# The experts' up products with the weights held and the tokens passing

## The chip, the core and the metric

The program runs on one core of one Trainium2 chip. The metric is the device time of one execution in microseconds (us). The five engines work side by side and are tied together by semaphores: TensorE (PE: matrix products; its weight loads, PEld, are a track of their own), VectorE (DVE), ScalarE (ACT), GpSimd (POOL, which here issues indirect DMAs, "scatters") and SyncE (SP, which issues plain DMAs).

## What is computed

A token stage, a linear attention with residual, and a feed-forward block of experts with residual, over 16 sequences of 193 rows of 128 numbers. The change touches the last block alone:

```python
shared = jax.nn.silu(xt @ sw1) * (xt @ sw3) @ sw2
scores = xt @ gate_w.T
_, idx = jax.lax.top_k(scores + biases, K)          # K = 2 of E = 8 experts
...
h = jax.nn.silu(jnp.einsum('td,edh->eth', xt, w1)) * jnp.einsum('td,edh->eth', xt, w3)
y = jnp.einsum('eth,ehd->etd', h, w2)
...
out = jnp.einsum('te,etd->td', comb, y) + shared
```

Here DIM is 128 and HID is 256. All inputs are float32.

## The kernel before

The program is written out engine by engine, with hand-set semaphores, in a fixed order on each engine. Eight groups of two sequences go through tokens and attention; their rows, normalised, are then scattered by GpSimd into a buffer in DRAM (`xs_dram`, line 812, 50 indirect DMAs), sorted by expert. Each expert's rows fill whole tiles of 128 rows; at most 56 tiles (TILES) are needed, and a table (`tab`) computed on the chip tells for each tile where its rows begin and which expert's weights it takes.

The expert stage runs over these 56 tiles. Each engine has a step function, called once a tile by `expert_steps`, and in one step it serves several tiles at different stations. For one tile, in order:

- SyncE loads its 128 rows into one of U = 8 buffers `xs` (line 428).
- TensorE transposes them (line 1605, `transposed`) into a PSUM bank.
- VectorE copies them out in two parts (lines 1236 and 1238, `untransposed`): `xsT_h`, rounded to a shorter float format (fp32r), and `xsT_l`, the remainder.
- TensorE multiplies (line 1616, `up`): the token columns are the weights in the array (128x128), the expert's w1 and w3 pass (512 columns), three times: high by high, high by low, low by high. The expert's place among the weights comes from a register.
- ScalarE takes the silu of the first half (line 735, `gate`), VectorE multiplies it by the second half (line 1249, `gated`). VectorE also copies the rows' destinations (`goal`, line 1245).
- TensorE transposes the product in two halves (line 1625, `hidden`), ScalarE copies it out (line 742, `turned`).
- TensorE multiplies by the expert's w2 (line 1636, `down`), in full float32; ScalarE copies the result out (line 749, `result`).
- GpSimd scatters the 128 result rows to `y_dram` (line 823).

TensorE's step t does `up` of tile t-2, `transposed` of tile t, `hidden` of tile t-3 and `down` of tile t-4. ScalarE's does `gate`, `turned` and `result` of three tiles in a row; VectorE's does `untransposed` of tile t and `gated` of tile t-2. Two slots (SLOTS) of every buffer alternate.

The experts' w1 and w3 also have to be split into a rounded part and a remainder before the stage: `round_w13` on ScalarE (line 601, 8 copies of 128x512, into the space of the patches, `xp_both`) and `remainder_w13` on VectorE (line 1114, 8 subtractions in place). They are put between the last group's attention, the shared expert's products (`shared_up`, `shared_silu`, `shared_mul`, `shared_down`, `shared_add`) and the choice of experts. TensorE waits for all eight remainders (`wl_done`) before the stage.

After the stage SyncE loads the scattered results back, VectorE and ScalarE weigh and add them, and the output is stored.

## Time and profile before

| | us |
|---|---|
| median of 3 runs | 275.21 (274.82 to 276.51) |
| profiled execution | 274.03 |
| its span, first to last instruction | 272.2 |
| PE busy, share of the span | 234.1 (86%) |
| DVE busy | 189.0 (69%) |
| ACT busy | 152.3 (56%) |
| POOL busy | 114.2 (42%) |
| mean granted TensorE clock | 0.982 of full speed |

Times in the trace count from the span's start. A row of the timeline has start and duration in us, engine, line and operation, what it writes and reads, the count of merged instructions, and in brackets the engine's idle time before it and who ended it. PE's ends are modelled, so overlapping PE rows are no contradiction: the distance between starts tells the pace. A float32 product stands as two instructions (each also with a weight load).

### The profile page before, as it was taken

To read this page: it belongs to the slowest core of one execution; us is meant where nothing else is said; L and a number is where in the kernel's file an instruction comes from. 1 tells how busy PE (TensorE), PEld (TensorE's weight loads), DVE (VectorE), ACT (ScalarE), POOL (GpSimd) and SP (SyncE) were. 2 spreads that over 40 slices of the span, in tenths; PEclk is the share of its full clock that TensorE was granted. 3 is DMA by queue.
4 is the path that set the end of the run, shared out by engine and by line. 5 is a ranking of instruction groups with operands and counts; after the bars stand their busy time and mean duration, and the time that the engine had idled before them with its cause. 6 is when DMAs were issued, how large, how long until landed. Compare 5 with 4: busy or idle time off the path is not lost.

```text
span 272.2 us, 5578 instructions
## 1 busy us (share of the span) xinstructions
PE 234.1 (86%) x1483; PEld 189.9 (70%) x1483; DVE 189.0 (69%) x739; ACT 152.3 (56%) x438; POOL 114.2 (42%) x121
## 2 busy tenths in 40 slices
PE   3898989998999898698897979899988899999840
PEld 2868778878878787565564558687776787877630
DVE  3538799969797969779758587465464566555792
ACT  3055676847575858659643166465455565555290
POOL 1400000546464646306457305556555565656500
PEclk9999999999999999979999999999999999999995
DMA  6999950424152010001014032232222222329556
GB/s 210 365 357 342 343 197 4 170 68 174 61 163 84 22 41 29 29 2 40 30 49 115 27 79 77 72 89 74 69 72 74 77 75 75 89 70 260 154 140 184
DMA packets 31565, 31.68 MB, mean 116 GB/s; under 512 B 4338, under 2 KB 27419, under 8 KB 30768
## 3 DMA queue, kind: packets, MB, share of 16 engines
q1 hardware_dynamic: 27240, 24.57, 30.5%
q0 software_dynamic: 3392, 6.36, 7.0%
q10 hardware_dynamic: 904, 0.41, 0.6%
q8 instruction: 13, 0.21, 0.3%
q14 instruction: 16, 0.13, 0.2%
HBM read 22.80 MB, written 9.03 MB: 117 GB/s over the span
## 4 chain that ended last, share of the span: by engine, by line
PE 55%; DVE 25%; issue 6%; ACT 6%; another core or an unknown queue 3%; DMA 2%; SPq 0%; DVEq 0%
PE bank L1616 12%; PE bank L1636 8%; PE bank L1625 5%; PE bank L1329 3%; PE bank L1605 3%; PE bank L1351 3%; PE bank L1535 3%; PE bank L1523 2%; PE bank L1520 2%; DVE hrow L1267 2%; DVE st L841 2%; PE bank L1412 2%; DMA xp_both<-in_patches 2%; DVE att L884 2%
## 5 line engine op out<-in xcount | busy, mean ns | idle before, releaser
L812 POOL DMA_INDIRECT xs_dram<-xd,pos_i x50 | 55.1, 1102 | 78.8 <-DVE pos_i L1001 66.0
L823 POOL DMA_INDIRECT y_dram<-att,goal x56 | 55.2, 985 | 49.2 <-ACT att L749 37.2
L1329 PE MATMUL bank<-wt,xp_both 128*128 128x128 f32 x288 | 40.6, 295 | 5.6 <-DMA xp_both<-in_patches 5.6
L1329 PEld LDWEIGHTS bank<-wt,xp_both 128*128 128x128 f32 x288 | 38.2, 207 | 7.0 <-DMA xp_both<-in_patches 5.9
L1236 DVE CAST xsT_h<-bank 128x128 fp32r<-128x128 f32 x56 | 16.3, 291 | 34.9 <-PE bank L1605 25.3
L1636 PE MATMUL bank<-w_sb,att 128*128 x224 | 36.2, 284 | 0.9 <-issue 0.5
L735 ACT ACTIVATE att<-bank 128x256 f32<-128x256 f32 x56 | 21.7, 388 | 22.2 <-PE bank L1616 13.7
L1636 PEld LDWEIGHTS bank<-w_sb,att 128*128 128x128 f32 x224 | 29.3, 191 | 2.8 <-issue 1.3
L1616 PE MATMUL bank<-xp_both,xsT_h 128*128 x56 | 26.8, 478 | 0.8 <-DVE xsT_l L1238 0.8
L742 ACT COPY att<-bank 128x256 f32<-128x256 f32 x56 | 20.9, 373 | 11.6 <-PE bank L1625 8.8
L1625 PE MATMUL bank<-cst,att 128*128 128x128 f32 x112 | 22.5, 282 | 5.5 <-DVE att L1249 5.4
L1249 DVE TENSOR_TENSOR att<-att,bank 128x256 f32<-128x256 f32 x56 | 23.1, 412 | 1.7 <-ACT att L735 1.7
L1625 PEld LDWEIGHTS bank<-cst,att 128*128 128x128 f32 x112 | 12.9, 140 | 14.6 <-DVE att L1249 10.6
L1616 PE MATMUL bank<-xp_both,xsT_l 128*128 x56 | 22.1, 395 | 0.0
L1616 PE MATMUL bank<-w,xsT_h 128*128 x56 | 21.9, 392 | 0.0
L749 ACT COPY att<-bank 128x128 f32<-128x128 f32 x56 | 15.0, 270 | 10.3 <-PE bank L1636 8.0
L1238 DVE TENSOR_TENSOR xsT_l<-bank,xsT_h 128x128 fp32r<-128x128 f32 x56 | 16.3, 292 | 1.9
L659 ACT ACTIVATE sh_s<-bank 128x384 f32<-128x384 f32 (+1 forms) x18 | 7.8, 454 | 17.3 <-PE bank L1523 14.5
L1520 PE MATMUL bank<-x2T,sw 128*128 128x384 f32 (+1 forms) x36 | 14.7, 490 | 1.3 <-DVE sh_h L1099 0.6
L1605 PE MATMUL bank<-cst,xs_all 128*128 128x128 f32 x56 | 15.1, 272 | 0.7 <-issue 0.7
L1535 PEld LDWEIGHTS bank<-sw_sb,sh_h 128*128 128x128 f32 (+1 forms) x88 | 10.3, 187 | 7.7 <-issue 5.2
L1535 PE MATMUL bank<-sw_sb,sh_h 128*128 128x128 f32 (+1 forms) x88 | 11.6, 280 | 4.7 <-DVE sh_h L1099 2.5
(210 smaller groups left out, 496.1 us busy)
## 6 DMA issues: line engine op xcount, KB each, us to landing
xp_both<-in_patches SPq DMA_DIRECT2D x6, 1152.0 KB
xs_all<-xs_dram SPq DMA_DIRECT2D x56, 64.5 KB
xd<-y_dram SPq DMA_DIRECT2D x8, 384.0 KB, 5.4
w<-in_w SPq DMA_DIRECT2D x2, 1024.0 KB, 10.9
y_dram<-att,goal POOLq DMA_INDIRECT x56
xs_dram<-xd,pos_i POOLq DMA_INDIRECT x50
xp_both<-in_patches SPq DMA_DIRECT2D x1, 768.0 KB, 5.5
hrow<-in_txt SPq DMA_DIRECT2D x2, 384.0 KB, 7.0
```

Of the source, the lines that this page charges most:

```text
L735: A(hs[q][:], bank[2 + q][:, 0:HID], ACT.Silu).then_inc(silu_done[at], 1)
L742: nc.scalar.copy(hmT[q][:], bank[4 + q][:, 0:HID].rearrange("p (m t) -> p m t", m=2)).then_inc(hmT_done[at], 1)
L812: nc.gpsimd.indirect_dma_start(out=xs_dram[:, :], out_offset=bass.IndirectOffsetOnAxis(ap=pos_i[0:rows, j, k:k + 1], axis=0), in_=xd[0:row ...
L823: nc.gpsimd.indirect_dma_start(out=y_dram[:, :], out_offset=bass.IndirectOffsetOnAxis(ap=goal[u][:, 0:1].bitcast(I32), axis=0), in_=ys[u][ ...
L1249: V.tensor_tensor(hm[q][:], hs[q][:], bank[2 + q][:, HID:2 * HID], ALU.mult).then_inc(hm_done[at], 1)
L1329: M(ps[:, 0:D], xp[p][:, k, :], wt[:, k, :], start=(k == 0), stop=False)
L1520: M(bank[second][:, 0:n], sw13[:, HID + P * m:HID + P * m + P], x, start=True, stop=True)
L1535: last = M(bank[3][0:rows, D * t:D * t + D], hidden_of(c, m)[:, P * t:P * t + rows], sw2_sb[:, m, :], start=(m == 0), stop=(m == 1))
L1605: T(bank[q][:, 0:P], xs[u][:, 0:D], ident).then_inc(tx_done[slot(u, 0)], 1)
L1616: last = M(bank[2 + q][:, 0:2 * HID], x[q][:], w[:, bass.ds(first * 2, 2 * HID)], start=(i == 0), stop=(i == 2))
L1625: last = T(bank[4 + q][:, P * m:P * m + P], hm[q][:, P * m:P * m + P], ident)
L1636: last = M(bank[6 + q][:, 0:D], hmT[q][:, m, :], w[:, bass.ds(first + m * D, D)], start=(m == 0), stop=(m == 1))
```

## The change

Nothing is split any more. The split copies of the weights and their 16 instructions ahead of the stage go. For each tile ScalarE copies w1 of its expert (`copy_w1`, 128x256) and VectorE copies w3 (`copy_w3`, 128x256) to one of two fixed places in the old space of the patches, `w13_at`; each reads the expert's offset from a register of its own, eight loaded at a time. `untransposed` is a single full copy. `up` then takes the copied weights, in four pieces of 128 columns, as the weights in the array, and lets the 128 token columns pass, in full float32. The result comes out turned: hidden units on the partitions, tokens along the columns. So the gate product needs no transposes, `hidden` and `turned` go, and `down` takes the gate product as it is. TensorE's step becomes `up` of tile t-2, `transposed` of tile t and `down` of tile t-3, ScalarE's `gate` of tile t, `result` of tile t-1 and `copy_w1` of tile t+2, VectorE's `untransposed` of tile t, `gated` of tile t-2 and `copy_w3` of tile t.

```diff
-        xsT_h = [sb(f"xsT_h{u}", [P, P], F32R) for u in range(2)]
-        xsT_l = [sb(f"xsT_l{u}", [P, P], F32R) for u in range(2)]
+        xsT = [sb(f"xsT{u}", [P, P]) for u in range(2)]
         w13_flat = w13[:].rearrange("p e h -> p (e h)")
-        w13_l = w13_flat.bitcast(F32R)
-        w13_h = xp_both[:].rearrange("p i k t -> p (i k t)")[:, 0:E * 2 * HID].bitcast(F32R)
+        w13_at = [xp_both[:].rearrange("p i k t -> p (i k t)")[:, u * 2 * HID:(u + 1) * 2 * HID] for u in range(2)]
...
-            def round_w13(e):
-
-                part = slice(e * 2 * HID, (e + 1) * 2 * HID)
-                nc.scalar.copy(w13_h[:, part], w13_flat[:, part]).then_inc(wh_done, 1)
...
-            def turned(n, u):
-                at, q = slot(u, 1), (u - 1) % 2
-
-                act.wait_ge(th_done[at], turns(n, u, 1))
-                after(act, dn_done[slot(u, 3)], turns(n, u, 3))
-                nc.scalar.copy(hmT[q][:], bank[4 + q][:, 0:HID].rearrange("p (m t) -> p m t", m=2)).then_inc(hmT_done[at], 1)
+            w_regs = [[act.alloc_register(f"act_at_{k}_{u}") for u in range(U)] for k in range(2)]
+
+            def copy_w1(n, u):
+                at = slot(u, 0)
+                if u == 0:
+                    act.reg_load(w_regs[n % 2], tab_e[0:1, U * n:U * n + U])
+                first = act.snap(w_regs[n % 2][u], min_val=0, max_val=(E - 1) * 2 * D)
+
+                after(act, up_done[at], turns(n, u, 2))
+                nc.scalar.copy(w13_at[at][:, 0:HID], w13_flat[:, bass.ds(first * 2, HID)]).then_inc(w1_copied[at], 1)
...
             def act_step(n, u):
                 if exists(n, u, 0):
                     gate(n, u)
                 if exists(n, u, 1):
-                    turned(n, u)
-                if exists(n, u, 2):
                     result(n, u)
-
-            expert_steps(act, act_step, 2)
+                if exists(n, u, -2):
+                    copy_w1((U * n + u + 2) // U, (u + 2) % U)
+
+            act.wait_ge(tab_done, 1)
+            copy_w1(0, 0)
+            copy_w1(0, 1)
+            expert_steps(act, act_step, 1)
...
-            def remainder_w13(e):
-
-                dve.wait_ge(wh_done, e + 1)
-                part = slice(e * 2 * HID, (e + 1) * 2 * HID)
-                V.tensor_tensor(w13_l[:, part], w13_flat[:, part], w13_h[:, part], ALU.subtract).then_inc(wl_done, 1)
...
+            def copy_w3(n, u):
+                at = slot(u, 0)
+                if u == 0:
+                    dve.reg_load(w_regs[n % 2], tab_e[0:1, U * n:U * n + U])
+                first = dve.snap(w_regs[n % 2][u], min_val=0, max_val=(E - 1) * 2 * D)
+
+                after(dve, up_done[at], turns(n, u, 2))
+                V.tensor_copy(w13_at[at][:, HID:2 * HID], w13_flat[:, bass.ds(first * 2 + HID, HID)]).then_inc(w3_copied[at], 1)
...
-                V.tensor_copy(xsT_h[q][:], bank[q][:, 0:P]).then_inc(xh_done, 1)
-                dve.wait_ge(xh_done, U * n + u + 1)
-                V.tensor_tensor(xsT_l[q][:], bank[q][:, 0:P], xsT_h[q][:], ALU.subtract
-                                ).then_inc(xsT_done[slot(u, 0)], 1)
+                V.tensor_copy(xsT[at][:], bank[at][:, 0:P]).then_inc(xsT_done[at], 1)
...
                 pe.wait_ge(xsT_done[at], turns(n, u, 2))
+                pe.wait_ge(w1_copied[at], turns(n, u, 2))
+                pe.wait_ge(w3_copied[at], turns(n, u, 2))
...
-                terms = [(xsT_h, w13_h), (xsT_h, w13_l), (xsT_l, w13_h)]
-                for i, (x, w) in enumerate(terms):
-                    last = M(bank[2 + q][:, 0:2 * HID], x[q][:], w[:, bass.ds(first * 2, 2 * HID)],
-                             start=(i == 0), stop=(i == 2))
+                for k in range(2 * HID // P):
+                    last = M(bank[2 + at][:, P * k:P * k + P], w13_at[at][:, P * k:P * k + P], xsT[at][:], start=True, stop=True)
                 last.then_inc(up_done[at], 1)
...
-                    last = M(bank[6 + q][:, 0:D], hmT[q][:, m, :], w[:, bass.ds(first + m * D, D)],
+                    last = M(bank[6 + at][:, 0:D], hm[at][:, P * m:P * m + P], w[:, bass.ds(first + m * D, D)],
                              start=(m == 0), stop=(m == 1))
```

In TensorE's program a steady step of the expert stage read like this before (the last word of a row is what it waits for; `ISA` and `REGISTER_ALU` compute addresses from registers; `bank` is PSUM, `att` the gate product and its turned copy, `cst` the identity, and `xp_both` the rounded weights):

```order
L1616 ISA [waits xsT_done0]
L1616 MATMUL bank2<-xp_both,xsT_h0 128x512
L1616 REGISTER_ALU
L1616 MATMUL bank2<-w13,xsT_h0 128x512
L1616 MATMUL bank2<-xp_both,xsT_l0 128x512
L1605 MATMUL bank0<-cst,xs_all 128x128 [waits xs_loaded6]
L1625 MATMUL bank5<-cst,att 128x128 [waits hm_done1]
L1625 MATMUL bank5<-cst,att 128x128
L1636 ISA [waits ys_done0,hmT_done0]
L1636 MATMUL bank6<-w2_sb,att 128x128
L1636 ISA
L1636 MATMUL bank6<-w2_sb,att 128x128
```

The same step now (the lines have new numbers: 1605 is now the up product, 1594 the transpose of the rows, 1616 the down product; `xp_both` now holds the copied weights):

```order
L1605 MATMUL bank2<-xsT0,xp_both 128x128 [waits w3_copied0,w1_copied0,xsT_done0]
L1605 MATMUL bank2<-xsT0,xp_both 128x128 x3
L1594 MATMUL bank0<-cst,xs_all 128x128 [waits xs_loaded4]
L1616 ISA [waits hm_done1]
L1616 MATMUL bank7<-w2_sb,att 128x128
L1616 ISA
L1616 MATMUL bank7<-w2_sb,att 128x128
```

The two transposes (1625) are gone, the wait for the gate product (`hm_done`) has moved from them to the down product, and the up product waits for three semaphores in place of one.

On ScalarE three rows made a step before: silu (735), the copy of the turned product (742) and the result (749).

```order
L735 ACTIVATE att<-bank3 128x256 [waits hm_done1,up_done1]
L742 COPY att<-bank4 128x256 [waits dn_done0,th_done0]
L749 COPY att<-bank7 128x128 [waits dn_done1]
L735 ACTIVATE att<-bank2 128x256 [waits hm_done0,up_done0]
L742 COPY att<-bank5 128x256 [waits dn_done1,th_done1]
L749 COPY att<-bank6 128x128 [waits dn_done0]
```

Now the start of the stage and its first steps read as follows (709 and 710 stood there before; 717 is the silu, 735 the result, 728 the copy of w1 with its address row ahead of it):

```order
L709 ACTIVATE sg<-by_slot 128x50 [waits top_done]
L710 ACT_TABLE_LOAD
L724 TENSOR_LOAD tab [waits tab_done]
L725 ISA
L728 COPY xp_both<-w13 128x256
L725 ISA
L728 COPY xp_both<-w13 128x256
L717 ACTIVATE att<-bank2 128x256 [waits up_done0]
L728 ISA [waits up_done0]
L728 COPY xp_both<-w13 128x256
L717 ACTIVATE att<-bank3 128x256 [waits up_done1]
L735 COPY att<-bank6 128x128 [waits dn_done0]
```

Ahead of the first silu stand a load of eight registers and two copies; in each step the copy of the turned product has given its place to the copy of a tile's w1, two tiles ahead, at the step's end.

On VectorE the stage began like this before, behind the last addition of the shared expert (1105):

```order
L1105 TENSOR_TENSOR hrow<-bank3,hrow 128x384 [waits sh_down]
L1236 CAST xsT_h0<-bank0 128x128 [waits tx_done0]
L1238 TENSOR_TENSOR xsT_l0<-bank0,xsT_h0 128x128 [waits xh_done]
L1236 CAST xsT_h1<-bank1 128x128 [waits tx_done1]
L1238 TENSOR_TENSOR xsT_l1<-bank1,xsT_h1 128x128 [waits xh_done]
L1236 CAST xsT_h0<-bank0 128x128 [waits up_done0,tx_done0]
L1238 TENSOR_TENSOR xsT_l0<-bank0,xsT_h0 128x128 [waits xh_done]
L1245 COPY goal0<-xs_all 128x1
L1249 TENSOR_TENSOR att<-att,bank2 128x256 [waits silu_done0]
```

And now (1094 is that addition, 1222 the copy out of PSUM, 1228 the destinations, 1232 the gate product, 1215 the copy of w3):

```order
L1094 TENSOR_TENSOR hrow<-bank3,hrow 128x384 [waits sh_down]
L1211 TENSOR_LOAD tab [waits tok_done,tab_done]
L1212 ISA
L1215 COPY xp_both<-w13 128x256
L1212 ISA
L1215 COPY xp_both<-w13 128x256
L1222 COPY xsT0<-bank0 128x128 [waits tx_done0]
L1222 COPY xsT1<-bank1 128x128 [waits tx_done1]
L1222 COPY xsT0<-bank0 128x128 [waits up_done0,tx_done0]
L1228 COPY goal0<-xs_all 128x1
L1232 TENSOR_TENSOR att<-att,bank2 128x256 [waits silu_done0]
L1215 ISA [waits up_done0]
```

A register load and two copies stand ahead of the first copy out of PSUM, each of these is one instruction instead of two, and the copy of w3 follows the gate product.

## Rows read from the trace of the kernel before

**Rows 1.** Busy times (and counts) of the engines in the expert stage; columns in its head.
```profile
core 0: us, PE busy (x) PEld busy (x) DVE busy (x) ACT busy (x) POOL busy (x), PEclk, DMA share, GB/s
159.50:251.50 92.00, 86.35 (x544) 70.30 (x545) 54.00 (x227) 50.06 (x162) 51.14 (x52) 1.00 0.33 90
```
**Rows 2.** Timeline of one undisturbed expert step.
```profile
164.21 0.27 PE L1605 MATMUL bank<-cst,xs_all 128*128 128x128 f32 x1
...
164.31 0.38 PE L1625 MATMUL bank<-cst,att 128*128 128x128 f32 x2
...
164.53 0.61 PE L1636 MATMUL bank<-w_sb,att 128*128 x4
...
165.16 0.41 DVE L1249 TENSOR_TENSOR att<-att,bank 128x256 f32<-128x256 f32 x1
...
165.68 0.27 PE L1605 MATMUL bank<-cst,xs_all 128*128 128x128 f32 x1
165.68 0.25 PEld L1625 LDWEIGHTS bank<-cst,att 128*128 128x128 f32 x2
```
**Rows 3.** Waits from 160 to 250 us: who waited for whom, us in total, times, longest.
```profile
PEld bank L1625 <- DVE att L1249: 10.2, 16, 1.5
```
**Rows 4.** Timeline of a disturbed expert step.
```profile
190.65 0.27 PE L1605 MATMUL bank<-cst,xs_all 128*128 128x128 f32 x1
...
190.82 0.98 POOL L823 DMA_INDIRECT y_dram<-att,goal  x1 [0.30 <-issue]
...
191.82 0.29 DVE L1236 CAST xsT_h<-bank 128x128 fp32r<-128x128 f32 x1 [1.33 <-PE bank L1616]
...
192.88 0.20 PEld L1625 LDWEIGHTS bank<-cst,att 128*128 128x128 f32 x2 [0.86 <-DVE att L1249]
```
**Rows 5.** Durations: by line (ns minimum/median/maximum), then groups by shape (busy us, mean ns).
```profile
L1636 PEld LDWEIGHTS bank<-w_sb,att x224: 186/192/192, 163.0 to 254.2; 128*128 128x128 f32 x112
L1636 PE MATMUL bank<-w_sb,att x224: 275/275/372, 163.1 to 254.3; 128*128 x112
...
L714 ACT COPY xd<-xd x4: 292/293/294, 137.4 to 138.0; 128x128 f32<-128x128 f32 x3, 16x128 f32<-16x128 f32 x1
...
L735 ACT ACTIVATE att<-bank 128x256 f32<-128x256 f32 x56 | 21.7, 388 | 22.2 <-PE bank L1616 13.7 <-issue 6.7 <-remote 1.9
L742 ACT COPY att<-bank 128x256 f32<-128x256 f32 x56 | 20.9, 373 | 11.6 <-PE bank L1625 8.8 <-remote 2.6
L749 ACT COPY att<-bank 128x128 f32<-128x128 f32 x56 | 15.0, 270 | 10.3 <-PE bank L1636 8.0 <-issue 1.1
...
L1014 DVE CAST bq_h<-bq_in 4x256 bf16<-4x256 f32 x1 | 0.3, 275 | 0.0
```
**Rows 6.** Line 1602, TensorE's load of eight registers.
```profile
L1602 PEldq TENSOR_LOAD <-tab x7: 588/607/774, 157.5 to 235.9; - x7
```
**Rows 7.** Timeline: scatters of GpSimd and operations of VectorE near them.
```profile
144.47 0.68 DVE L1114 TENSOR_TENSOR w<-w,xp_both 128x512 fp32r<-128x512 f32 x1
...
144.63 1.35 POOL L812 DMA_INDIRECT xs_dram<-xd,pos_i  x1 [0.30 <-issue]
...
145.47 0.17 DVE L1176 CAST tf<-ti 128x8 f32<-128x8 int32 x1
...
148.81 0.96 POOL L812 DMA_INDIRECT xs_dram<-xd,pos_i  x1 [0.31 <-issue]
...
149.37 0.38 DVE L1192 TENSOR_SCALAR gone<-te,cst 128x8 f32<-128x8 f32 x1
...
157.77 0.17 DVE L1210 CAST tab_n<-t_n 128x16 int32<-128x16 f32 x1
```
**Rows 8.** Timeline: the last steps ahead of the expert stage.
```profile
155.84 0.69 DVE L1114 TENSOR_TENSOR w<-w,xp_both 128x512 fp32r<-128x512 f32 x1
...
158.13 1.28 ACT L728 ACT_TABLE_LOAD   x1
...
159.49 0.49 PE L1616 MATMUL bank<-xp_both,xsT_h 128*128 x1 [0.75 <-DVE xsT_l L1238]
```

76 lines of the change are left out of this document (27 added, 49 removed).

## The prediction, made before the change was run

> **What bounds the kernel now.** I read the table of stretches first, then the timeline of a single expert step, then the waits, and last the timeline just ahead of the expert stage. From its first up product at 159.5 us to its last at 251.5 the expert stage takes a third of the span, and TensorE is busy for 86.35 of these 92.00 us at a granted clock of 1.00 (the level of 2.4 GHz), while VectorE, ScalarE and GpSimd are each busy for some 50 to 54 [rows 1]. So TensorE's order of work sets the pace, but a busy TensorE is not one that never waits, so the next step is one tile in the timeline [rows 2]: the transpose of one tile starts at 164.21, that of the next at 165.68. Undisturbed, a tile costs 1.47 us. The 56 tiles stand at 55 distances, which would need 80.9 us; the last up product itself takes about 1.0 of the 92.00, so the distances share some 91, and about 10 us are lost to something else. The waits name it: TensorE's weight loads for the turned product (line 1625) waited 16 times, 10.2 us in total, for VectorE's gate product (line 1249) [rows 3]. In the undisturbed step that product ends at 165.16 + 0.41 = 165.57 and the load that needs it starts at 165.68 [rows 2]: 0.11 us of slack, so any delay ahead of it reaches TensorE.
>
> The delay itself is seen in a disturbed step [rows 4]. A transpose starts at 190.65 and lasts 0.27, so it is over at 190.92; the VectorE conversion that reads it starts at 191.82, having been idle for 1.33. TensorE's results are there, but whoever waits for them learns of it 0.9 us late. That happens while GpSimd's scatters follow each other without a pause: the one at 190.82 waited for nothing but issue, and it ends at 190.82 + 0.98 = 191.80, just when VectorE wakes. That the scatters hold the signals back is my reading; that the signals come late is in the rows.
>
> **The change, part by part.** *TensorE's step.* Removed for each tile: three up products of 512 columns in the split format and two transposes. Added: four full products of 128 columns. A full product of 128 columns stands in the trace as two passes; the four passes of the down product span 0.61 in all with 0.275 for the last one [rows 2, 5], so their starts lie (0.61 - 0.275) / 3 = 0.112 apart. The up product then takes 8 x 0.112 = 0.89, the transpose of the next tile 0.11, the down product 4 x 0.112 = 0.45: 1.45 us against 1.47. So dropping the split does not make TensorE's own work shorter in any way that counts: 0.02 x 56 = 1.1 us. If every one of the eight passes started a load late (0.19 instead of 0.112, the length of a weight load [rows 5], as if none were covered), a tile would take 0.6 more and the stage 35 us; against that stands the down product, which has the same shape and whose four loads are covered.
>
> *The slack.* Here the larger term lies. In the new step the up product's result is ready at 8 x 0.112 + 0.16 = 1.06 after the step's start, the silu takes 0.39 [rows 5] (1.10 to 1.49), and the gate product 0.41 behind it, to about 1.93. VectorE reaches it earlier, since one copy of 0.29 out of PSUM takes the place of two operations of 0.29 [rows 4, 5]. The product now goes straight to the down product, whose weight load comes at 1.45 + 0.89 + 0.11 - 0.09 = 2.36: 0.43 of slack in place of 0.11. Each of the 16 waits could become 0.3 shorter, 16 x 0.3 = 4.8. Shorter waits let the scatters run denser, and then signals are held back more often, so I keep 3.0 of it (bounds: nothing, and all 10.2).
>
> *The copies of a tile's weights.* On ScalarE the copy of 128x256 takes the place of the copy of the turned product, 0.37 [rows 5]. Reading SBUF it should be a little dearer, by the 0.29 for 128 columns from SBUF against 0.27 from PSUM [rows 5]: 0.40. ScalarE's tile is 0.39 + 0.27 + 0.40 = 1.06 of 1.45. On VectorE the nearest row is a conversion of 256 columns within SBUF, 0.275 [rows 5], on 4 partitions only; the bounds are that and the gate product's 0.41. VectorE's tile is 0.29 + 0.41 + 0.28 and the small index copy, under 1.15 of 1.45. Both copies are due at 2 x 1.45 = 2.9 (the up product two steps on). VectorE's is done at 1.93 + 0.28 = 2.2; ScalarE's follows the result copy, which can begin when the down product is out at 1.45 + 0.16 = 1.6, so at 1.6 + 0.27 + 0.40 = 2.3. Cover: 0.6. What is new is what stands behind them: ScalarE's copy comes after the result copy, which waits for the down product, and the next silu stands behind both; VectorE's next conversion out of PSUM stands behind its copy; and TensorE now waits for both copies before each up product, with the next transpose and a down product queued behind. With a delay of up to 0.4 on any of these nothing is late; beyond it TensorE waits.
>
> *Register loads.* ScalarE and VectorE each read eight offsets per eight tiles; TensorE's own load of that kind takes 0.61 [rows 6]. Most lies in time in which the engine waits anyway. I put 0.5 us on these loads and on collisions, with bounds of 0 and 7 x 2 x 0.61 = 8.5.
>
> *The port of VectorE and GpSimd.* In the rows a scatter that began at 144.63 while VectorE subtracted two SBUF tiles (144.47, 0.68) took 1.35 in place of the 0.96 of others, and VectorE's conversion at 145.47, within that same scatter, took 0.17, as much as one at 157.77 with no scatter near [rows 7]. One operation at 149.37, within the scatter from 148.81, took 0.38 for eight columns and ended with it [rows 7], which may be a wait. So a scatter can be lengthened by up to the copy's 0.28, and the copy is mostly not held up. A scatter lengthened so needs 0.96 + 0.28 and the 0.3 of issue, 1.54; that would be the pace if it met every tile, still under the 1.65 of today. The Trainium skill (SBUF — State Buffer, section "Who interferes with whom") goes further: copies that use both of VectorE's ports and GpSimd's instructions exclude each other for a whole instruction, whichever began first. By that rule the new copy could wait for a whole scatter; the trace agrees for a scatter that waits for VectorE, and its conversion of 0.17 inside a scatter speaks against the other half. What it would do here is the third rival.
>
> *Ahead of the stage.* Eight roundings on ScalarE and eight subtractions on VectorE go. Most are covered: VectorE is idle again right after them. Two places count: the subtraction at 155.84 stands on the path right before the last shared products (0.6), and the one at 144.47 lengthens a scatter of the last run by 0.4 [rows 7, 8]. Added are the first two copies: ScalarE's table load ends at 158.13 + 1.28 = 159.41, the first copy at 159.81, so the first up product starts near 159.87 instead of 159.49 [rows 8]: 0.4 lost. Sum: 0.6 won (bounds: 0.8 lost; 2.0 won, if runs of scatters end earlier one after the other). *Behind the stage* each tile has one station less, so the last scatter comes earlier by the two transposes (0.38 as a pair [rows 2]) and the copy behind them (0.37 [rows 5]) with its signals: 0.85.
>
> *Sum.* 1.1 + 3.0 + 0.6 + 0.85 - 0.5 = 5.05. The profiled execution took 274.03 (span 272.20 and 1.83 around it), so 269.0; the median of the runs is 1.2 above the profiled one, so 270.1, rounded to 270.0.
>
> **The rivals.** *First: the scatters set the pace (chance 0.20).* If signals are held back until the run of scatters pauses, a tile takes its 1.65 whatever TensorE's step is, and the slack wins nothing. For it: dense scatters stand at every late signal that I looked at. Against it: steps of 1.47 follow each other as well. Only the ends of the stage win: 275.2 - 0.6 - 0.85 = 273.8.
>
> *Second: the slack swallows the late signals (0.12).* Then the whole 10.2 goes, and with the floor and the ends 275.2 - 10.2 - 1.1 - 1.45 = 262.5. Against it: delays of 0.9 exceed 0.43.
>
> *Third: VectorE's copy waits for the scatter (0.13).* The scatter starts when the result is copied, near 1.92 in a step, which is when VectorE gets to its copy. If the copy waits half a scatter on average, VectorE's tile is 1.10 + 0.49 = 1.59, above TensorE's 1.45, and it becomes the bound; with the 0.18 that late signals add today, 1.77 against 1.65, so 0.12 x 56 = 6.7 more and less 1.45 at the ends: 280.5. It decides from a mean wait of 0.35 on. The port rule named above would give this.
>
> **How the numbers follow.** The forecast, 270.0, has 0.55; its own range is 266 to 273. A measurement of this kernel tells about 1%, 2.8 us, from no change. Faster by over that is nearly all of the forecast (0.52) and the second rival (0.12), with 0.03 of the first: 0.67. Within it: 0.03 + 0.17 + 0.02 = 0.22. Slower: 0.11 of the third. The range runs from 263.0, short of the second rival's value, to 278.5, leaving out most of the third.
>
> **What would show it.** Right: undisturbed steps of 1.45, eight passes 0.11 apart at the up product, ScalarE's copy near 0.40 and VectorE's near 0.28, the weight loads' wait for the gate product well under 10.2. Wrong: a VectorE copy of 0.5 or more when a scatter runs, steps of 1.65 as before with slack left over, TensorE waiting for one of the copies, or a first up product later than 160.

## The result and the profile after

The changed kernel took 279.63 us (median of 34 runs, 275.39 to 285.30) and the kernel before 276.04 beside it (34 runs, 272.20 to 282.30). The ratio is 1.0107, with an interval of 1.0073 to 1.0142: about 1% slower, 3 us, where 270.0 was forecast; this ratio and those below compare the fast runs of both kernels alone, since runs in a slower state, at a lower clock, are some per cent longer. In both kernels a run takes some 2.2 us more for each 0.01 by which the mean granted clock is lower; fitted over all runs on one chip (12 and 23), the two kernels lie 1.6 us apart at a clock of 0.97 (278.0 and 276.4).

TensorE's work in the expert stage came out as forecast. The first row is the table of stretches of the changed kernel, to be held against [rows 1]: 85.09 busy in 92.00 us, so 6.9 us without work where there were 5.65.

```profile
168.00:260.00 92.00, 85.09 (x713) 80.49 (x712) 53.95 (x224) 48.98 (x162) 52.22 (x53) 1.00 0.32 88
```

The timeline of the changed kernel shows a good step and a held one, one after the other (start, us, engine, line, operation, and in brackets the idle time before it and its releaser).

```profile
202.05 0.27 PE L1594 MATMUL bank<-cst,xs_all 128*128 128x128 f32 x1
...
202.61 1.06 PE L1605 MATMUL bank<-xsT,xp_both 128*128 128x128 f32 x8
...
203.35 0.98 POOL L812 DMA_INDIRECT y_dram<-att,goal  x1 [0.47 <-issue]
...
203.50 0.27 PE L1594 MATMUL bank<-cst,xs_all 128*128 128x128 f32 x1
...
204.06 1.06 PE L1605 MATMUL bank<-xsT,xp_both 128*128 128x128 f32 x8
204.79 0.38 ACT L717 ACTIVATE att<-bank 128x256 f32<-128x256 f32 x1 [1.41 <-PE bank L1605]
...
204.86 0.29 DVE L1222 COPY xsT<-bank 128x128 f32<-128x128 f32 x1 [1.57 <-PE bank L1594]
...
205.21 0.42 DVE L1232 TENSOR_TENSOR att<-att,bank 128x256 f32<-128x256 f32 x1
...
205.76 0.71 PE L1616 MATMUL bank<-w_sb,att 128*128 x4 [0.54 <-DVE att L1232]
```

From transpose to transpose it is 203.50 - 202.05 = 1.45, and the eight passes of the up product start (1.06 - 0.28) / 7 = 0.11 apart. But the up product that ends at 202.61 + 1.06 = 203.67 is answered by ScalarE only at 204.79, and the transpose that ends at 203.77 only at 204.86: 1.1 us late, 0.46 after the end of the scatter that ran from 203.35 to 204.33. Then the gate product is late, and the down product waits for it. This is the picture of [rows 4] with other lines. Leaving out the first two tiles, 43 of the 108 up products and transposes are answered 0.5 us or more after their end (31 before, and 31 in the second execution of the changed kernel below). The waits from 168 to 260 us are these (us in total, times, longest). The first two hold ordinary idle time as well (without scatters, below, VectorE's wait for the transpose comes to 25.5 in 49 times), so they alone don't show that a signal is late; the "issue" of the weight load is a wait for the gate product too, whose end lies 0.13 ahead of the load in these steps.

```profile
DVE xsT L1222 <- PE bank L1594: 20.5, 26, 1.8
ACT att L717 <- PE bank L1605: 17.6, 24, 1.6
...
PEld bank L1616 <- issue: 7.1, 12, 1.3
...
PE bank L1616 <- DVE att L1232: 3.9, 6, 1.0
```

Durations in the changed kernel (ns, minimum/median/maximum): the two copies of weights cost what the nearest rows had said [rows 5], and the scatters are as long as they were [rows 4].

```profile
L1215 DVE COPY xp_both<-w x56: 281/289/469, 166.9 to 258.9; 128x256 f32 x56
...
L728 ACT COPY xp_both<-w x56: 396/407/422, 166.7 to 258.5; 128x256 f32 x56
...
L812 POOL DMA_INDIRECT y_dram<-att,goal x56: 982/983/1086, 171.1 to 264.3; - x56
```

The steps ahead of the stage, which answer to [rows 8]:

```profile
157.48 0.85 POOL L801 DMA_INDIRECT xs_dram<-xd,pos_i  x1 [0.30 <-issue]
...
160.16 0.56 DVE L1094 TENSOR_TENSOR hrow<-bank,hrow 128x384 f32<-128x384 f32 x1 [4.48 <-remote]
...
161.09 0.25 DVE L1178 CAST tab<-bank 1x112 int32<-1x112 f32 x1
...
163.12 2.65 PE L1524 MATMUL bank<-sw_sb,sh_h 128*128 128x128 f32 x12
...
165.61 0.38 PE L1594 MATMUL bank<-cst,xs_all 128*128 128x128 f32 x2
165.81 0.56 DVE L1094 TENSOR_TENSOR hrow<-bank,hrow 128x384 f32<-128x384 f32 x1 [0.46 <-PE bank L1524]
166.73 0.71 ACT L728 COPY xp_both<-w 128x256 f32 x2
166.91 0.49 DVE L1215 COPY xp_both<-w 128x256 f32 x2 [0.54 <-issue]
...
167.66 1.05 PE L1605 MATMUL bank<-xsT,xp_both 128*128 128x128 f32 x7 [1.67 <-DVE xsT L1222]
```

Two things are new here. VectorE sits idle for 4.48 us, until 1.8 us after the last scatter of the last run (which ends at 158.33), before it adds slice 4 (line 1094), and the table of the tiles (line 1178), for which the stage waits, comes behind that. And between the first transpose and the first up product there lie 2.05 us instead of 1.16: VectorE first adds slice 5, then loads its offsets (the 0.54 of issue), copies two tiles' weights (0.49) and only then turns to the transposed tile.

That execution had a lowered clock in stretches that the change doesn't touch, so the account is made from a second one of the same kernel (the first experiment, clock 0.965), against the profiled one of before (0.982). Marks in the traces: end of the two short transposes that make the tile table (line 1572, before 1583), first transpose of the stage, start of the first and the last up product, end of the span.

| stretch, us | before | changed | difference |
|---|---|---|---|
| start to the two short transposes | 151.08 | 152.11 | +1.03 |
| to the first transpose of the stage | 7.25 | 9.11 | +1.86 |
| to the first up product | 1.16 | 2.04 | +0.88 |
| to the last up product (55 distances) | 91.06 | 91.91 | +0.85 |
| to the end of the span | 21.65 | 20.63 | -1.02 |
| span | 272.20 | 275.80 | +3.60 |

The first line is a clock of 0.93 in the first 50 us, against 1.00; the other four make +2.6. Not all of that is the change's own work: in the second line the granted clock was 0.81 on average in both executions of the changed kernel, against 1.00 before, so that TensorE's last shared product (line 1524, the row at 163.12) takes 2.65 and 2.43 us, where it takes 1.50 in two other runs with the same instructions ahead of the stage at a clock of 1.00. What that costs is worked out below, at about 0.9.

### The profile page after: what moved, and what is told of

Read it like the earlier page. It is cut to its first block, busy times and chain, and to the rows that moved or that the text cites. A ratio compares the mean times of both kernels' runs of the same rounds, so it can differ in the third digit from the quotient of the medians.

```text
span 281.1 us, 5967 instructions
## 1 busy us (share of the span) xinstructions
PE 239.7 (85%) x1651; PEld 207.0 (74%) x1651; DVE 185.2 (66%) x731; ACT 147.9 (53%) x430; POOL 113.8 (41%) x121
## 4 chain that ended last, share of the span: by engine, by line
PE 58%; DVE 23%; issue 6%; ACT 4%; another core or an unknown queue 4%; DMA 2%; DVEq 1%; SPq 0%; ACTq 0%
PE bank L1605 18%; PE bank L1616 9%; PE bank L1318 6%; PE bank L1594 2%; DVE sh_h L1088 2%; PE bank L1340 2%; PE bank L1387 2%; DVE st L830 2%; PE bank L1524 2%; PE bank L1401 2%; DMA xp_both<-in_patches 2%; PE bank L1363 2%; PE bank L1421 1%; PE bank L1389 1%
## 5 line engine op out<-in xcount | busy, mean ns | idle before, releaser
L1605 PE MATMUL bank<-xsT,xp_both 128*128 128x128 f32 x448 | 60.1, 277 | 4.3 <-issue 2.2
L1605 PEld LDWEIGHTS bank<-xsT,xp_both 128*128 128x128 f32 x448 | 54.5, 192 | 6.0 <-issue 3.9
L1222 DVE COPY xsT<-bank 128x128 f32<-128x128 f32 x56 | 16.2, 290 | 29.6 <-PE bank L1594 20.5
L728 ACT COPY xp_both<-w 128x256 f32 x56 | 22.8, 408 | 2.9 <-issue 2.9
L1215 DVE COPY xp_both<-w 128x256 f32 x56 | 18.1, 324 | 3.2 <-issue 3.2
L1524 PEld LDWEIGHTS bank<-sw_sb,sh_h 128*128 128x128 f32 (+1 forms) x88 | 11.7, 206 | 7.7 <-issue 5.8
L1524 PE MATMUL bank<-sw_sb,sh_h 128*128 128x128 f32 (+1 forms) x88 | 12.7, 298 | 4.8 <-DVE sh_h L1088 2.8
L1509 PE MATMUL bank<-x2T,sw 128*128 128x384 f32 (+1 forms) x36 | 14.7, 490 | 2.4 <-DVE sh_h L1088 2.4
L1512 PE MATMUL bank<-x2T,sw 128*128 128x384 f32 (+1 forms) x36 | 14.9, 498 | 0.0
L537 ACT ACTIVATE xrow<-hrow,nm,rs 128x128 f32<-128x128 f32 x24 | 10.9, 487 | 6.1 <-DVE nm L849 4.2
L483 ACT ACTIVATE att<-bank 128x512 f32<-128x512 f32 x8 | 4.8, 597 | 15.0 <-PE bank L1340 12.4
```

The costliest lines, as they stand in the source:

```text
L728: nc.scalar.copy(w13_at[at][:, 0:HID], w13_flat[:, bass.ds(first * 2, HID)]).then_inc(w1_copied[at], 1)
L1215: V.tensor_copy(w13_at[at][:, HID:2 * HID], w13_flat[:, bass.ds(first * 2 + HID, HID)]).then_inc(w3_copied[at], 1)
L1222: V.tensor_copy(xsT[at][:], bank[at][:, 0:P]).then_inc(xsT_done[at], 1)
L1524: last = M(bank[3][0:rows, D * t:D * t + D], hidden_of(c, m)[:, P * t:P * t + rows], sw2_sb[:, m, :], start=(m == 0), stop=(m == 1))
L1605: last = M(bank[2 + at][:, P * k:P * k + P], w13_at[at][:, P * k:P * k + P], xsT[at][:], start=True, stop=True)
```

## The experiments

Below, "mean distance" is the time from the first up product's start to the last's, over 55, and "the two short transposes" are those of the tile table. Ratios are to the kernel before on the same chip, with their intervals.

**The changed kernel again** (no edit).

> The changed kernel unaltered, for an execution whose granted clock is not lowered ahead of the experts' stage and for times beside the kernel before on one chip. Theory A (GpSimd's scatters set the mean pace, whatever TensorE's step is): with a clean clock the mean distance of the up products over the 55 steps stays 1.65 to 1.68 us though undisturbed steps are 1.45, the first up product comes about 2.0 us after the first transpose (1.16 before), and the ratio of times is 1.005 to 1.014. Theory B (the profile after lost its time to the lowered clock alone): mean distance at most 1.60 and a ratio below 1.00. Theory C (the copies of weights wait for the scatter's use of the port): VectorE's weight copy at a median of 0.45 or more.

Mean distance 1.671, first up product 2.04 behind the first transpose, VectorE's copy 0.34 on average: what theory A said, and not B or C. The ratio of this round was 1.0021 (0.9963 to 1.0079), under the 1.005 to 1.014 of theory A: in this round the times don't tell the two kernels apart.

**Scatters taken out of the changed kernel.**

```diff
-            for t in range(TILES):                       (GpSimd)
-                nc.gpsimd.indirect_dma_start(out=y_dram[:, :], ..., in_=ys[u][:], ...)
+                    sp.wait_ge(ys_done[t % SLOTS], t // SLOTS + 1)      (SyncE)
+                    sp.dma_start(y_dram[t * P:t * P + P, :], ys[t % U][:]).then_inc(y_sent[t % U], 16)
```

> The changed kernel with GpSimd's 56 indirect scatters of results replaced by plain transfers from SyncE's queue to rows 128t of a larger buffer; results of the two choices are then not found by token, so the last additions work on other rows. Theory A: late signals of TensorE go, the mean distance of the up products falls from 1.67 to 1.45 to 1.50, the stage from first to last up product from 92 to 80 to 83 us, the whole time by 8 to 12 us. Theory B (what holds the steps is TensorE, VectorE and ScalarE waiting for one another, not the scatters): mean distance stays at 1.6 or more. Theory C: VectorE's weight copy falls from 0.32 mean to 0.28 or less and the late signals stay.

**Scatters taken out of the kernel before** (the same edit).

> The kernel before with the same replacement of the scatters by plain transfers. Theory A: mean distance of the up products falls from 1.656 to 1.47 to 1.52 and the 16 waits of the hidden products' weight load nearly go, so that this kernel is within 1% of the changed one without scatters apart from the start. Theory B (the slack of 0.11 us is what the waits of before come from, whoever is late): 10 or more of the 16 waits stay, mean distance at 1.55 or more.

First the changed kernel without scatters, then the kernel before without them, each from near the start of the stage to its last tile (columns as in [rows 1]):

```profile
163.00:245.00 82.00, 82.00 (x716) 81.64 (x716) 52.44 (x225) 52.10 (x164) 0.00 (x0) 0.98 0.31 84
```

```profile
160.50:241.60 81.10, 80.82 (x543) 70.10 (x542) 53.91 (x225) 52.41 (x162) 0.00 (x0) 1.00 0.31 84
```

TensorE hardly stops (80.82 of 81.10 us busy in the kernel before, all of 82.00 in the changed one). The changed kernel's distances are 1.45 at the median (the mean is 1.486, with one of 2.61 at the start), those of before 1.467 on average. So each kernel runs at its own undisturbed step as soon as GpSimd doesn't scatter, and behind the first two tiles none of the 108 signals is 0.5 or more late in either: theory A. Times: 272.83 (ratio 0.9928, 0.9870 to 0.9985) and 269.69 (0.9802, 0.9716 to 0.9887). With the scatters both need 10 to 12 us more in the stage: (1.656 - 1.467) x 55 = 10.4 before, (1.671 - 1.45) x 55 = 12.2 now. The whole time of the changed kernel falls by less than the 8 to 12 expected, from 279.47 to 272.83, since behind the last up product 26.5 us follow where there were 20.7 (27.5 and 21.7 in the kernel before). The two are still 3.1 us apart without scatters, 1.2%; the way to the first transpose (8.23 and 7.25 from the two short transposes) and from there to the first up product (1.91 and 1.16) hold 1.7 of it. The slack is there as forecast: in the run without scatters 0.41 lies between the gate product's end and the down product's weight load.

**Half of the scatters.**

```diff
-            for t in range(TILES):
+            for t in range(0, TILES, 2):       (odd tiles: plain transfer by SyncE)
```

> The changed kernel with GpSimd scattering the even tiles alone; the rows of the odd tiles go out by plain transfers from SyncE's queue, and the last additions read those rows in place of the right ones. Scatters are then 2.9 us apart. If a signal is held only while one scatter's rows move beside the next one's issue, the holds go: mean distance 1.45 to 1.50, waits of VectorE for the transposes under 5 us in all. If each scatter by itself holds a signal, the mean lies halfway, 1.53 to 1.60.

```profile
166.00:246.00 80.00, 80.00 (x712) 79.60 (x712) 52.64 (x225) 51.83 (x163) 26.77 (x27) 1.00 0.30 83
```

Mean distance 1.457, TensorE busy throughout, ratio 0.9746 (0.9678 to 0.9815). VectorE still waited 13.6 us for transposes, 28 times, but that is its ordinary idle time: behind the first two tiles it took each transposed tile at most 0.10 after the transpose's end, and ScalarE each up product at most 0.33 after its end. So scatters that stand 2.9 us apart held no signal for long, and the slack wasn't put to the test; with every tile scattered signals come up to 1.6 late.

**More room between the engines** (four buffers for weights, activations, products and up banks; the down product a step later; weight copies a step earlier; first copies ahead of the stage). The core of it:

```diff
-                    last = M(bank[2 + at][...], w13_at[at][...], xsT[at][:], ...)
+                    last = M(bank[2 + (u - 2) % 4][...], w13_at[(u - 2) % 4][...], xsT[at][:], ...)
-                if exists(n, u, 3):
+                if exists(n, u, 4):
                     down(n, u)
```

> The changed kernel with more room between the engines: four buffers instead of two for the held weights, for the activations and products of a tile and for the up product's banks; the down product a step later, the weight copies a step earlier, VectorE's ahead of its product; the first copies ahead of the stage, as in the earlier experiment. Everything is computed, with the same scatters. Theory A1 (signals of TensorE that fall beside the scatters come up to 1.4 us late, and the pace falls to 1.65 because the changed kernel's room of 0.43 us is too small for that): with some 1.9 us of room the mean distance of the up products falls to 1.45 to 1.52, the stage by 8 to 12 us, the time to 264 to 269 us, faster than both kernels. Theory A2 (the scatters have a rate of their own, about 1.65 us for a tile, whatever room there is): mean distance stays 1.63 to 1.70, time 273 to 278.

Theory A1, my own, fell. Mean distance 1.738, against 1.707 of the changed kernel with one idle instruction on the same chip (below), and above theory A2's 1.63 to 1.70 too; its four runs took 280.39 to 287.33, those of the kernel before there 280.54 to 288.35. The timeline of the version with more room:

```profile
204.47 0.98 POOL L814 DMA_INDIRECT y_dram<-att,goal  x1 [0.30 <-issue]
204.82 0.28 PE L1609 MATMUL bank<-xsT,xp_both 128*128 128x128 f32 x1
204.93 0.27 PE L1598 MATMUL bank<-cst,xs_all 128*128 128x128 f32 x1
...
205.76 0.98 POOL L814 DMA_INDIRECT y_dram<-att,goal  x1 [0.30 <-issue]
...
207.53 0.38 ACT L733 ACTIVATE att<-bank 128x256 f32<-128x256 f32 x1 [3.01 <-remote]
207.60 0.29 DVE L1229 COPY xsT<-bank 128x128 f32<-128x128 f32 x1 [2.91 <-remote]
...
207.95 1.16 PE L1609 MATMUL bank<-xsT,xp_both 128*128 128x128 f32 x8 [0.85 <-DVE xsT L1229]
```

An up product ends at 204.82 + 0.28 = 205.10 and a transpose at 205.20; they are answered at 207.53 and 207.60, 2.4 us late, when two scatters 0.30 apart are over (the second at 206.74). TensorE has run ahead in that time until it needs the copy of that transposed tile, and stops all the same. The room went into longer holds.

**A longer step** (one more product into columns that nobody reads).

```diff
+                M(bank[at][:, P:2 * P], w13_at[at][:, 0:P], xsT[at][:], start=True, stop=True)
                 for k in range(2 * HID // P):
```

> The changed kernel with one more pass of 128x128 in every up product, into columns that nobody reads: TensorE's undisturbed step becomes 1.56 instead of 1.45 us. Theory A (scatters and held signals set the mean): mean distance of the up products 1.66 to 1.72, time at most 2 us more. Theory B (each step's own length adds to the stage): mean distance 1.78, 6 us more.

The edit was larger than its expectation said: a full product is two passes, so the step became 1.67, not 1.56. The mean distance rose to 1.823, by 0.15 for 0.22: theory A's "whatever the step is" doesn't hold either. The cost over the own step fell with the step's length: 0.22 at 1.45, 0.19 at 1.47, 0.15 at 1.67. The timeline shows a held signal of this version:

```profile
202.56 1.06 PE L1606 MATMUL bank<-xsT,xp_both 128*128 128x128 f32 x8
...
203.08 0.98 POOL L812 DMA_INDIRECT y_dram<-att,goal  x1 [0.36 <-issue]
...
203.46 0.27 PE L1594 MATMUL bank<-cst,xs_all 128*128 128x128 f32 x1
...
204.48 0.38 ACT L717 ACTIVATE att<-bank 128x256 f32<-128x256 f32 x1 [1.37 <-PE bank L1606]
204.55 0.29 DVE L1222 COPY xsT<-bank 128x128 f32<-128x128 f32 x1 [1.71 <-PE bank L1594]
```

The up product ends at 203.62, half-way through the scatter of 203.08 to 204.06, and is answered 0.42 after the scatter's end. Over the stage, of 57 ends of up products and transposes that lay 0.5 to 1.0 us behind the start of a scatter 46 were answered 0.5 or more late; of the 49 others 5. That place doesn't carry over: in the changed kernel's profile none of the 10 ends that lay there was late, and the held ones shown above lay 0.32 and 0.42 behind a scatter's start. What carries over is how closely the scatters stand. Take the ends between the start of one scatter and the start of the next, late as above, and call the scatter close when it began less than 0.55 after the end of the one before:

| version | late behind a close scatter | late behind another |
|---|---|---|
| before | 31 of 72 | 0 of 30 |
| changed (two executions) | 42 of 87, 31 of 85 | 1 of 17, 0 of 19 |
| longer step | 46 of 54 | 5 of 50 |
| more room | 67 of 69 | 4 of 33 |
| half of the scatters | none is close | 0 of 102 |

Of four runs one took 276.39 and three 283.90 to 285.03 at much the same clock; what let that one through is open.

**First copies of weights ahead of the stage.**

```diff
             shared_mul(5, 1)
+            copy_w3(0, 0)
+            copy_w3(0, 1)
...
             shared_silu(EARLY, 0)
+            copy_w1(0, 0)
+            copy_w1(0, 1)
             shared_silu(EARLY, 1)
```

> The changed kernel with the first two pairs of weight copies and their register loads moved ahead of the stage: VectorE's behind its product of slice 5, ScalarE's ahead of its last shared activation. If the start of the stage is late because of them, the first up product comes 1.1 to 1.3 us after the first transpose instead of 2.0, and the time falls by 0.6 to 1.0 us. If the stage's pace is set by the scatters, the mean distance of up products stays 1.65 to 1.68. If the start is held by something else (the last shared addition, the table of the activation), nothing is gained.

The first up product came 1.02 behind the first transpose: the 0.9 are won back. Mean distance 1.677; the four runs took 274.40 to 279.56, not enough for a ratio. The rows show the other late place, unchanged: the short transposes end at 151.48 + 0.26, the last scatter at 153.55, and VectorE goes on at 155.32.

```profile
151.48 0.26 PE L1573 MATMUL bank<-cst,tab_cols 56*1 56x56 f32 x2
...
152.70 0.85 POOL L802 DMA_INDIRECT xs_dram<-xd,pos_i  x1 [0.30 <-issue]
...
155.32 0.56 DVE L1095 TENSOR_TENSOR hrow<-bank,hrow 128x384 f32<-128x384 f32 x1 [4.43 <-remote]
...
156.40 1.05 PE L1510 MATMUL bank<-x2T,sw 128*128 128x384 f32 x2 [1.89 <-DVE sh_h L1089]
...
158.53 2.42 PE L1525 MATMUL bank<-sw_sb,sh_h 128*128 128x128 f32 x12
...
160.78 0.38 PE L1595 MATMUL bank<-cst,xs_all 128*128 128x128 f32 x2
...
161.80 0.38 PE L1606 MATMUL bank<-xsT,xp_both 128*128 128x128 f32 x1 [0.63 <-DVE xsT L1227]
```

**What held that place back.** The next nine runs put back, as idle work, some of the sixteen instructions that the change had removed, or moved one in the kernel before. An idle subtraction writes to a region of `xp_both` that nobody reads.

```diff
+            V.tensor_tensor(idle, w13_flat[:, 6 * 2 * HID:7 * 2 * HID], w13_flat[:, 5 * 2 * HID:6 * 2 * HID], ALU.subtract)
             shared_add(4)
```

> The changed kernel with one idle subtraction of 128x512 on VectorE, at the place where the seventh remainder stood (ahead of the addition of slice 4), its result read by nobody. Theory D (the signals of TensorE that are held during the last scatters come through about 2 us sooner when VectorE works beside them): VectorE's addition of slice 4 starts 2.3 to 3.5 us after the two short transposes instead of 3.6 to 3.9, the table's copy at 154 to 154.5 instead of 156.3 to 156.7, the first transpose of the stage 1.5 to 2.3 us earlier (158.3 to 159.2), and the time falls by 1.5 to 2.3 us. Rival (the signals are late by chance or by the lowered clock): the table's copy stays at 4.5 us behind the two short transposes and the time stays.

```diff
             remainder_w13(5)
+            remainder_w13(6)
...
-            remainder_w13(6)
             shared_add(4)
```

> The kernel before with the seventh remainder moved up to stand right behind the sixth, so that VectorE does nothing beside the last three scatters; everything is computed. Theory D: the table's copy comes 4.4 to 4.6 us behind the two short transposes instead of 2.3 to 3.3, the first transpose 1.2 to 2.2 us later (159.5 to 160.7), the time rises by as much. Rival: no change within 0.5 us.

```diff
+            round_w13(0) ... round_w13(7)              (ScalarE, at the old places)
+            remainder_w13(0) ... remainder_w13(7)      (VectorE, at the old places)
```

> The changed kernel with the eight roundings on ScalarE and the eight subtractions on VectorE put back at their old places, as idle work into scratch. Theory D: the first transpose comes at 158.3 to 159.2 us, as in the kernel before, 1.5 to 2.3 us earlier than in the changed kernel, though 7 us of work are added on the two engines. Rival (the reason of the forecast: the removed work gave 0.6 to 1.0 us): the first transpose comes 0.6 to 1.0 us later than in the changed kernel, 161.7 to 162.4.

```diff
             shared_mul(3, 1)
+            V.tensor_tensor(idle, ...)
```

> The changed kernel with one idle subtraction of 128x512 on VectorE behind its product of slice 3, where the sixth remainder stood (it lies beside the second scatter of the last group, which took 1.35 us in the kernel before and 0.96 in the changed one). Theory E (that subtraction stretches one scatter by 0.4 us and so puts the later scatters out of step with TensorE's signals): second scatter 1.3 to 1.4 us, VectorE's addition of slice 4 at 0.9 to 2.4 us behind the two short transposes instead of 3.6, first transpose 7.2 to 7.4 us behind them instead of 8.2 to 9.1. Rival: the addition stays at 3.6; then it is the roundings on ScalarE or several of them together.

The deeper version with that subtraction as well:

> The deeper version with that subtraction as well. If Theory E and Theory A1 both hold: first transpose 7.2 to 7.4 us behind the two short transposes, mean distance 1.45 to 1.52, time 1.2 to 2 us under the deeper version alone. If Theory E falls, the same as the deeper version within 1 us; the mean distance then repeats that of the deeper version.

The roundings alone, the subtractions alone, and the last rounding alone:

> The changed kernel with ScalarE's eight roundings put back as idle work, no subtractions. If the roundings decide (Theory F: they set when ScalarE hands the shared products on, and so which of TensorE's signals fall beside the last scatters): VectorE's addition of slice 4 at 0.9 to 2.4 us behind the two short transposes, first transpose of the stage 7.2 to 7.4 us behind them. If the subtractions decide: 3.6 to 3.9 and 8.2 to 9.6.

> The changed kernel with VectorE's eight subtractions put back as idle work (of other parts of the weights), no roundings. Theory G (two or more subtractions beside the scatters decide, as one alone did not): addition of slice 4 at 0.9 to 2.4 us behind the two short transposes, first transpose 7.2 to 7.4 us behind them. If the roundings decide: 3.6 to 3.9 and 8.2 to 9.6.

> The changed kernel with the eighth rounding alone on ScalarE, ahead of the activations of slice 4. If that instruction, which lies 0.3 us ahead of the last group's first scatter, decides: 0.9 to 2.4 and 7.2 to 7.4 us as above; else 3.6 to 3.9 and 8.2 to 9.6.

And the sixth and the seventh subtraction together:

> The changed kernel with the sixth and the seventh subtraction alone, at their places. If the pair decides: second scatter of the last group 1.35 us, VectorE's addition of slice 4 at 0.9 to 2.4 us behind the two short transposes, first transpose 7.2 to 7.4 us behind. If the earlier subtractions matter too: 3.6 to 3.9 and 8.2 to 9.6, and ScalarE's copy of the turned rows of the last group stays 7.6 to 7.7 us behind the second logarithm (6.7 to 7.2 with all eight).

Measured, us behind the two short transposes, with the length of the last group's second scatter and the mean granted clock from the short transposes to the first transpose of the stage. The two rows with scatters of results taken out, and that of the longer step, have the same instructions ahead of the stage as the version that they come from.

| version | split work present | second scatter | addition of slice 4 | first transpose | clock |
|---|---|---|---|---|---|
| before | all | 1.35 | 2.31 | 7.25 | 1.00 |
| before, scatters of results taken out | all | 1.35 | 0.91 | 7.25 | 1.00 |
| before, seventh subtraction moved | all | 1.35 | 0.93 | 7.26 | 1.00 |
| changed (two executions) | none | 0.96 | 3.64, 3.65 | 9.09, 9.11 | 0.81, 0.81 |
| changed, scatters of results taken out | none | 0.96 | 3.62 | 8.23 | 1.00 |
| changed, longer step | none | 0.96 | 3.62 | 8.23 | 1.00 |
| one subtraction (the seventh) | 7th | 0.96 | 3.59 | 9.05 | 0.81 |
| split back | all | 1.36 | 0.90 | 7.22 | 1.00 |
| sixth subtraction | 6th | 1.36 | 3.85 | 8.46 | 1.00 |
| deeper, sixth | 6th | 1.36 | 3.84 | 9.64 | 0.82 |
| roundings | eight roundings | 0.96 | 3.62 | 8.99 | 0.82 |
| subtractions | eight subtractions | 1.36 | 0.92 | 7.25 | 1.00 |
| last rounding | 8th rounding | 0.96 | 3.59 | 9.25 | 0.82 |
| pair | 6th, 7th | 1.35 | 0.91 | 6.90 | 1.00 |

The first transpose is late in two steps. Where the addition comes 3.5 to 3.9 behind and the clock stays at 1.00, the first transpose comes at 8.2 to 8.7 (8.23 in the changed kernel's own order): about 1.0 for the held signal. Where the clock falls as well, it comes at 9.0 to 9.6: about 0.9 more. Over all traces TensorE waited 1.8 to 2.1 us ahead of its next shared product in the 13 executions with the late addition, and in 8 of these its clock then fell to the 1.2 GHz level ahead of the first transpose; in the 7 others it waited 0.6 to 0.95, and the clock didn't fall there. That the wait brings the fall isn't shown. In the kernel before the addition came at 2.31 once and at 0.91 once, with the first transpose at 7.25 both times.

Theories D and E, each of one instruction, fell: neither the seventh nor the sixth brings the signal forward. Together they do, and with all sixteen present the seventh may stand at either place; the roundings do nothing (theory F fell, G held). The pair's rows, beside those above of the version with early copies, whose last group of scatters starts at the same 143.97:

```profile
145.07 0.68 DVE L1106 TENSOR_TENSOR xp_both<-w 128x512 fp32r<-128x512 f32 x1
145.23 1.35 POOL L802 DMA_INDIRECT xs_dram<-xd,pos_i  x1 [0.30 <-issue]
...
150.68 0.96 POOL L802 DMA_INDIRECT xs_dram<-xd,pos_i  x1 [0.30 <-issue]
...
150.78 0.68 DVE L1106 TENSOR_TENSOR xp_both<-w 128x512 fp32r<-128x512 f32 x1
151.42 0.26 PE L1583 MATMUL bank<-cst,tab_cols 56*1 56x56 f32 x2
...
152.59 0.56 DVE L1095 TENSOR_TENSOR hrow<-bank,hrow 128x384 f32<-128x384 f32 x1 [1.12 <-PE bank L1535]
...
156.69 1.58 PE L1535 MATMUL bank<-sw_sb,sh_h 128*128 128x128 f32 x12 [0.95 <-DVE sh_h L1089]
...
158.58 0.41 PE L1605 MATMUL bank<-cst,xs_all 128*128 128x128 f32 x2 [0.32 <-issue]
```

The short transposes end at 151.74 and 151.68, VectorE goes on at 155.32 and 152.59, the first transpose of the stage starts at 160.78 and 158.58: 2.2 us between them, though the pair only adds two instructions whose results nobody reads. Some 0.9 of that is the clock (0.81 and 1.00 in this stretch; the last shared product takes 2.42 and 1.58); against the two runs of the changed kernel at a clock of 1.00 the pair wins 1.3. The sixth subtraction reads two tiles in SBUF and lengthens the scatter that begins 0.16 behind it from 0.96 to 1.35 (the seventh begins 0.10 behind a scatter, which keeps its 0.96). The Trainium skill (SBUF — State Buffer, section "Who interferes with whom") has VectorE instructions with two SBUF inputs contend with GpSimd's reads. The row of 1.35 agrees. Why it takes the two to let TensorE's signals through between the scatters is open. The times of these runs add little: the seventh 1.0268 (1.0121 to 1.0414), before with it moved 1.0130 (0.9956 to 1.0305), split back 1.0250 (1.0038 to 1.0462), the sixth 1.0181 (1.0143 to 1.0220), deeper with the sixth 1.0028 (0.9994 to 1.0063; mean distance 1.697), the pair 1.0014 (0.9932 to 1.0097); the three that ran once took 276.75 (roundings), 275.04 (subtractions) and 280.25 (last rounding).

**Both places mended.**

> The changed kernel with all sixteen instructions back as idle work and the first weight copies ahead of the stage. If these two places and the pace are all of the loss: first transpose 7.2 to 7.4 us behind the two short transposes, first up product 0.8 to 1.1 us behind it, mean distance 1.65 to 1.70, and the time within 0.5% of the kernel before. If more is lost elsewhere: 0.7% or more above it.

Ratio 1.0009 (0.9852 to 1.0167). In its profiled execution (clock 0.942 over the span) the sixth subtraction missed the second scatter (0.96), and the signal was late again (3.46): nothing can be read of the sum.

> The changed kernel with the eight subtractions back as idle work on VectorE, no roundings, and the first weight copies ahead of the stage. If the two places add: first transpose 7.2 to 7.4 us behind the two short transposes, first up product 0.8 to 1.1 us behind it instead of 1.7 to 2.0, mean distance still 1.65 to 1.70, and a ratio to the kernel before of 0.990 to 1.000. If the early copies push the subtractions off their place beside the scatters: first transpose 8.2 to 9.2 us behind, ratio 1.002 to 1.010.

Ratio 0.9959 (0.9903 to 1.0014). The first transpose came 7.72 behind the short transposes, outside the 7.2 to 7.4 expected though the clock was 1.00 in that stretch, and the first up product 0.74 behind it; mean distance 1.661. Together that is 8.46 from the short transposes to the first up product, against 8.41 in the kernel before and 11.15 in the changed one. So with the two places mended the start of the stage is won back, and the time can't be told from that of the kernel before.

## Why the prediction was wrong

- *TensorE's step, 1.47 to 1.45*: right, and the passes stand 0.11 apart.
- *The copies*: right, 0.41 on ScalarE and 0.29 (median) on VectorE; TensorE waited for one of them once, 0.4 us. In the second execution VectorE's took 0.34.
- *The slack*: this step failed, and it was the largest term. The 16 waits were to become 0.3 shorter each, and 3.0 us of that was kept. The slack did grow, to 0.41, but the stage became 0.85 longer: the held signals cost 12.2 us over the own step instead of 10.4, and the down product's weight load waits 12 times, 7.1 us, so 0.59 each time where it was 0.64. The argument took the delay at VectorE as given and subtracted the slack from it. The runs show that TensorE's signals are held by scatters that follow each other closely, and for longer when there is more room: up to 2.5 us in the version with more room, where 37 of 55 pauses between scatters are under 0.5, against 1.6 and 28 in the changed kernel. Without scatters nothing is lost, and with half of them no answer takes more than 0.33. Between the two kernels themselves the holds don't grow so: before, 33 of the pauses are that short and the longest hold is 1.6 as well. Why 0.3 more of slack doesn't save even a part of these holds stays open.
- *Ahead of the stage*: this step failed in sign. 0.6 was to be won. Two subtractions were to give 1.0 by going, the sixth (at 144.47) and the eighth (at 155.84). The sixth is one of the pair that the signals need: without the split work the first transpose comes 1.9 us later, about 1.0 of it by held signals and 0.9 by the clock that fell in these executions; the forecast had no term for either. The eighth may have given part of its 0.6, since with the pair alone the first transpose comes at 6.90, with all eight at 7.25. The first copies cost 0.9, not 0.4: the forecast looked at ScalarE's table load and left out that VectorE's load of offsets (0.54) and its copies (0.49) stand behind the addition of slice 5 and ahead of its first look at the stage's transposes. In three traces with a clock of 1.00 ahead of the stage ScalarE's copies come last instead, and the first up product 1.91 to 1.92 behind the first transpose.
- *Behind the stage*: 0.85 forecast, 1.0 measured.
- *The rivals*: the first, scatters set the pace, was right that the slack wins nothing, and too simple in that a tile takes 1.65 whatever the step is (1.82 with a step of 1.67, 1.74 with more room). It also took the start of the stage, which loses, as a gain. The second fell with the slack. The third fell: the median copy is 0.29 in one execution and 0.34 in the other, beside scatters. The Trainium skill's rule on VectorE's and GpSimd's ports (SBUF — State Buffer, section "Who interferes with whom") by which such a copy could wait for a whole scatter isn't seen here: the longest of 56 took 0.47, where copies with no scatter beside them take 0.29, so a copy waits in part at most.
- *Signs named*: a first up product later than 160 and distances of 1.65 with slack left over were the signs of a wrong forecast, and both came.

Sum by the account above: +1.9 (ahead: held signals about 1.0, the clock about 0.9), +0.9 (first copies), +0.85 (stage), -1.0 (behind) = +2.6, against the 3 us of the ratio. In how many of the 34 timed runs the clock fell there isn't known.

## What to carry to other kernels

When an engine's waits end in another engine's late answer, ask what makes the answer late before pricing slack: one run with the suspect taken out (here plain transfers for scatters) tells whether it is the cause, and one with more room tells whether slack can cover the delay or the delay grows with it. Work that looks idle beside a run of transfers isn't always free to remove: after such an edit look again at the first wait behind it, and at the granted clock of that very stretch, before a difference is put down to the edit. New loads and copies ahead of a stage belong where their engine idles, not just ahead of the loop that uses them.

## What was not expected of the hardware

A signal of TensorE that falls into or behind a GpSimd scatter which closely followed another (less than 0.55 us after its end) is often answered late: 31 of 72 by 0.5 us or more in the kernel before, 42 of 87 in the changed kernel, up to 1.6 us late, and up to 2.5 in the version with more room, with ScalarE and VectorE idle until then. Behind other scatters it is 0 of 30 and 1 of 17, and with scatters 2.9 us apart no answer takes more than 0.33. Through which path the signal is held was not found. And two idle subtractions of 0.68 us on VectorE, one beside the second of eight scatters and one later, bring a held signal forward by 2.7 us (3.64 to 0.91), while either alone doesn't.
